# Down's 64-row tile as two column groups in plain fp32, with half rows moved and six weight buffers

**Profile.** The page is one execution under the profiler, slowest core; times in us unless marked ns, Lnnn a source line. Parts: engine busy times, 40 slices in busy tenths (PEclk is TensorE's granted clock), DMA queues, the critical chain, the costliest instruction groups (busy, mean ns, idle before and its releaser), DMA issues.

```text
span 2345.0 us, 57873 instructions
## 1 busy us (share of the span) xinstructions
PE 2244.9 (96%) x21300; PEld 1994.8 (85%) x21300; DVE 1652.4 (70%) x4183; ACT 1496.0 (64%) x4302; POOL 1470.1 (63%) x1949
## 2 busy tenths in 40 slices
PE   5999999999999999999999999969999999999999
PEld 5888888888888888888888888858898989889897
DVE  4788778887888788888887888766555555554543
ACT  2777777777777777777877777754444444444442
POOL 5556755765666656675675576447666667676663
PEclk8999999999999999999999999979999999999999
DMA  6555655655665665565575566646665656566661
GB/s 164 118 136 124 182 131 135 170 145 124 160 157 129 147 174 123 137 176 138 124 183 133 133 164 154 142 133 227 207 221 171 222 179 215 188 202 196 191 210 56
DMA packets 349915, 376.46 MB, mean 161 GB/s; under 512 B 169663, under 2 KB 235327, under 8 KB 347585
## 3 DMA queue, kind: packets, MB, share of 16 engines
q1 hardware_dynamic: 327616, 322.52, 51.5%
q0 software_dynamic: 22016, 50.24, 6.4%
HBM read 196.50 MB, written 88.23 MB: 121 GB/s over the span
## 4 chain that ended last, share of the span: by engine, by line
PE 67%; SPq 10%; DVE 9%; DMA 5%; issue 4%; ACT 3%; POOL 1%; POOLq 0%; DVEq 0%; ACTq 0%
PE p_score L529 9%; PE p_turn L529 9%; SPq L1366 9%; PE p_proj L293 9%; PE p_proj L551 8%; PE p_turn L382 7%; PE p_proj L303 6%; DVE prob L915 4%; PE p_score L368 4%; PE p_att L403 4%; PE p_att L551 4%; DMA sum_rows<-res 2%; DMA q_land<-stage 2%; PE p_misc L502 2%; DVE xt L833 1%
## 5 line engine op out<-in xcount | busy, mean ns | idle before, releaser
L915 DVE CUSTOM_DVE_ANT_0 prob<-p_score,mask 128x384 f32<-128x384 f32 x768 | 578.0, 831 | 138.2 <-PE p_score L368 135.3
L648 ACT ACTIVATE prob<-prob,neg_max 128x384 f32<-128x384 f32 (+1 forms) x1024 | 595.2, 582 | 16.6
L382 PE MATMUL p_turn<-ident,prob 128*128 128x128 f32 x2816 | 431.0, 277 | 9.7 <-ACT prob L648 6.7
L293 PE MATMUL p_proj<-xt,wt 128*128 128x256 f32 x3072 | 395.8, 284 | 9.3 <-DVE xt L833 7.3
L293 PEld LDWEIGHTS p_proj<-xt,wt 128*128 128x128 f32 x3072 | 386.2, 191 | 16.6 <-issue 16.6
L368 PE MATMUL p_score<-ks,qn 96*128 96x384 f32 (+1 forms) x1024 | 342.4, 390 | 29.1 <-DVE row_max L915 19.7
L382 PEld LDWEIGHTS p_turn<-ident,prob 128*128 128x128 f32 x2816 | 330.1, 141 | 41.1 <-ACT prob L648 8.9
L662 ACT ACTIVATE probT<-p_turn 128x512 f32<-128x512 f32 x448 | 261.9, 585 | 133.6 <-PE p_turn L382 133.3
L1194 POOL CAST qn<-q_land 96x1024 fp32r<-96x1024 f32 x128 | 258.3, 2019 | 0.1
L1181 POOL CAST stage<-stage 128x256 fp32r<-128x256 f32 x256 | 101.6, 397 | 249.1 <-ACT stage L617 247.9
L727 ACT ACTIVATE wsplit<-wraw 128x2048 fp32r<-128x2048 f32 x96 | 180.0, 1908 | 119.3 <-PE p_att L551 118.4
(11 more groups left out here) (135 smaller groups left out, 4044.4 us busy)
## 6 DMA issues: line engine op xcount, KB each, us to landing
q_land<-stage SPq DMA_DIRECT2D x512, 64.0 KB, 2.0
ks<-stage SPq DMA_DIRECT2D x512, 64.0 KB
wraw<-in_L_ffn_w_gate SPq DMA_DIRECT2D x32, 1024.0 KB, 5.7
wraw<-in_L_ffn_w_up SPq DMA_DIRECT2D x32, 1024.0 KB, 6.7
wraw<-in_L_ffn_w_down SPq DMA_DIRECT2D x32, 1024.0 KB, 5.2
res<-in_L_attn_x SPq DMA_DIRECT2D x64, 256.0 KB, 3.3
sum_rows<-res SPq DMA_DIRECT2D x64, 256.0 KB, 2.7
xn_rows<-xn SPq DMA_DIRECT2D x64, 256.0 KB, 3.0
```

Source lines behind the costliest of these rows:

```text
L293: m = e.matmul(p_proj[:, r, 0:QT], wt[:, which, a, k, f * P:(f + 1) * P], xt[:, b, k, :], start=i == 0, stop=i == 3 * KT - 1)
L382: m = e.transpose(p_turn[:, n % 2, g * P:(g + 1) * P], prob[:, (s * QH + g) % SR, jj * P:(jj + 1) * P], ident[:])
L648: a = e.activation(prob[:, slot, 0:wd], prob[:, slot, 0:wd], ACT.Exp, bias=neg_max[:, par, T, g:g + 1], scale=SCALE, accum_out=row_sum[:, ...
L915: e.tensor_tensor_reduce(prob[:, slot, 0:CH * wd].rearrange("p (t c) -> p c t", c=CH), p_score[:, g % 2, 0:CH * wd].rearrange("p (c t) -> ...
```

**Old kernel.**

| | before |
|---|---|
| median of 3 runs | 2349.13 us (2337.09 to 2351.58) |
| the profiled execution: its own time | 2346.76 us |
| its span in the trace | 2345.0 us |
| TensorE matmul, weight load | 2244.9 us (96%), 1994.8 us (85%) |
| VectorE, ScalarE, GpSimd | 1652.4 (70%), 1496.0 (64%), 1470.1 us (63%) |
| DMA, mean rate | 376.46 MB, 161 GB/s |

**Task.**

```python
C = int(math.ceil(CAPACITY_FACTOR * T / E))      # 1.25 * 8192 / 32 = 320
...
buf = jnp.zeros((E * C + 1, H), dtype=x.dtype).at[slot].set(xt)
buf = buf[:E * C].reshape(E, C, H)
g = jnp.einsum('ech,ehf->ecf', buf, w_gate)
u = jnp.einsum('ech,ehf->ecf', buf, w_up)
y = jnp.einsum('ecf,efh->ech', jax.nn.silu(g) * u, w_down)
out_tok = y.reshape(E * C, H)[jnp.clip(slot, 0, E * C - 1)]
out_tok = jnp.where(accepted[:, None], out_tok * gate[:, None], 0.0)
return (xt + out_tok).reshape(B, S, H)
```

**Patch.** Down's 64-row tile is no longer made of fp32r parts: it is eight matmuls in plain fp32, of the hidden values and the weights as loaded. The left 256 columns of its y go to partitions 0 to 63, the right 256 to partitions 64 to 127, each by a column group of 64 of TensorE. Its y, the base it adds to and the scatter are then 128 half-rows of 256 elements, with a list of half-row numbers made once. The hidden values are kept for a whole expert, and split for 256 rows rather than 320. There are six weight buffers for four, `xg` lies ahead of them, and a weight buffer of Down also waits for the Down that reads it.

```diff
-    RW = 4
+    RW = 6
+    RE = 4
...
+    out_half_rows = out.rearrange("b s (h e) -> (b s h) e", h=2)
...
-        hid = sb("hid", [P, 2, CAP])
-        hparts = sb("hparts", [P, 2, KT, CAP], F32R)
+        hid = sb("hid", [P, 2, KT, CAP])
+        hparts = sb("hparts", [P, 2, KT, LAST * P], F32R)
...
-                    for j in range(3 * KT):
-                        f, (a, b) = j // 3, TERMS[j % 3]
-                        w.wait_ge(s_hhi, x_ * KT + f + 1)
-                        w.wait_ge(s_hlo, x_ * KT + f + 1)
-                        m = e.matmul(ybank[n % 3][0:wd, :], hparts[:, a, f, r * P:r * P + wd],
-                                     wsplit[:, i % RS, b, f, :], start=j == 0, stop=j == 3 * KT - 1)
+                    if r == LAST:
+                        for f in range(KT):
+                            for h in range(2):
+                                m = e.matmul(ybank[n % 3][h * wd:(h + 1) * wd, 0:HALF],
+                                             hid[:, x_ % 2, f, r * P:r * P + wd],
+                                             wraw[:, i % RW, f, h * HALF:(h + 1) * HALF],
+                                             start=f == 0, stop=f == KT - 1, skip_group_check=True)
+                    else:
...
-                e.activation(hparts[:, 0, f, :], hid[:, n % 2], ACT.Copy).then_inc(s_hhi, 1)
+                e.activation(hparts[:, 0, f, :], hid[:, x_ % 2, f, 0:LAST * P], ACT.Copy).then_inc(s_hhi, 1)
...
-                if n >= 2:
-                    w.wait_ge(s_hhi, n - 1)
+                w.wait_ge(s_down, NR * (x_ - 1))
...
+                e.indirect_dma_start(
+                    out=yb[:, x_ % 2, LAST, 0:HALF], out_offset=None, in_=out_half_rows[:, :],
+                    in_offset=bass.IndirectOffsetOnAxis(ap=half_row_of[:, x_:x_ + 1], axis=0),
+                    bounds_check=2 * TOK - 1, oob_is_err=False).then_inc(s_yb[x_ % 2], 16)
...
                     if kind == 2:
                         w.wait_ge(s_eloP, before + 1)
+                        w.wait_ge(s_down, NR * (before + 1))
...
-            for i in range(RW):
+            for i in range(RE):
                 load_w(i)
             step(NS - 1)
-            load_w(RW)
             step(NS)
-            load_w(RW + 1)
-            step(NS + 1)
-            load_w(RW + 2)
-            for s in range(NS + 2, LAST_STEP):
+            w.wait_ge(s_masked, NS * QH)
+            w.wait_ge(s_pout, 2 * KT * NQ)
+            w.wait_ge(s_tabturn, 1)
+            for i in range(RE, RW):
+                load_w(i)
+            for s in range(NS + 1, LAST_STEP):
```

More of the change, by code:

```diff
@@ L56, in build @@
     NR = -(-CAP // P)
-    RW = 4
+    RW = 6
+    RE = 4
     RS = 4
     wide_of = [min(P, CAP - r * P) for r in range(NR)]
+    HALF, LAST = E // 2, NR - 1
+    assert wide_of[LAST] == P // 2
     SCALE = float(D) ** -0.5
@@ L113, in build @@
         gate_of = sb("gate_of", [P, NR, NX])
+        half_row_of = sb("half_row_of", [P, NX], U32)
+        which_half = sb("which_half", [P, 1])
         ident = sb("ident", [P, P])
@@ L180, in build @@
                    ao[:, 4:8, :].rearrange("p t e -> p (t e)")]
-        tab_rows = q_land[0:NX, :, :].bitcast(F32).rearrange("n c t -> n (c t)")[:, 0:2 * CAP]
+        tab_rows = q_land[0:NX, :, :].bitcast(F32).rearrange("n c t -> n (c t)")[:, 0:2 * NR * P]
         c1.close()
+        xg = sb("xg", [P, 2, NR, E])
         wraw = sb("wraw", [P, RW, KT, FF])
-        xg = sb("xg", [P, 2, NR, E])
         yb = sb("yb", [P, 2, NR, E])
@@ L240, in build @@
             1, 2, 3, 5, 6, 8, 9, 11, 13, 15, 16, 17, 18)
-        N_CONST = 25
+        N_CONST = 27
         turn_banks = [p_turn[:, 0, :], p_turn[:, 1, :], p_score[:, 0, :], p_score[:, 1, :]]
@@ L483, in turn_table @@
             def turn_table():
-                w.wait_ge(s_tabin, 16)
+                w.wait_ge(s_tabin, 32)
                 w.wait_ge(s_add, 2 * NQ - 1)
@@ L488, in turn_table @@
                     for v in range(2):
-                        m = e.transpose(p_misc[0:wide_of[r], (2 * r + v) * NX:(2 * r + v + 1) * NX],
-                                        rows[:, r * P:r * P + wide_of[r], v], ident[0:NX, 0:NX])
+                        m = e.transpose(p_misc[:, (2 * r + v) * NX:(2 * r + v + 1) * NX],
+                                        rows[:, r * P:(r + 1) * P, v], ident[0:NX, 0:NX])
                 m.then_inc(s_tabturn, 1)
@@ L539, in down @@
                     n = NR * x_ + r
-                    split_done(i)
+                    if r == 0:
+                        split_done(i)
                     if n >= 3:
@@ L546, in down @@
                         w.wait_ge(s_vadd, TPQ * NQ)
-                    for j in range(3 * KT):
-                        f, (a, b) = j // 3, TERMS[j % 3]
-                        w.wait_ge(s_hhi, x_ * KT + f + 1)
-                        w.wait_ge(s_hlo, x_ * KT + f + 1)
-                        m = e.matmul(ybank[n % 3][0:wd, :], hparts[:, a, f, r * P:r * P + wd],
-                                     wsplit[:, i % RS, b, f, :], start=j == 0, stop=j == 3 * KT - 1)
+                    if r == LAST:
[6 more added lines that the diff above has]
+                    else:
+                        for j in range(3 * KT):
+                            f, (a, b) = j // 3, TERMS[j % 3]
+                            w.wait_ge(s_hhi, x_ * KT + f + 1)
+                            w.wait_ge(s_hlo, x_ * KT + f + 1)
+                            m = e.matmul(ybank[n % 3][:, :], hparts[:, a, f, r * P:(r + 1) * P],
+                                         wsplit[:, i % RS, b, f, :], start=j == 0, stop=j == 3 * KT - 1)
                     m.then_inc(s_down, 1)
@@ L985, in table_out @@
                 for r in range(NR):
[L986 to L989, removed]
+                    e.tensor_copy(token_of[:, r, :], p_misc[:, 2 * r * NX:(2 * r + 1) * NX])
+                    e.tensor_copy(gate_of[:, r, :], p_misc[:, (2 * r + 1) * NX:(2 * r + 2) * NX])
+                e.tensor_scalar(half_row_of[:], p_misc[:, 2 * LAST * NX:(2 * LAST + 1) * NX], 2.0, which_half[:, 0:1],
+                                ALU.mult, ALU.add).then_inc(s_token, 1)
             def attention_done():
@@ L1027, in hidden @@
                 w.wait_ge(s_up, n + 1)
-                if n >= 2:
-                    w.wait_ge(s_hhi, n - 1)
-                e.tensor_tensor(hid[:, n % 2], sg[:, n % 2], p_turn[:, n % 2, 0:CAP], ALU.mult).then_inc(s_hid, 1)
+                w.wait_ge(s_down, NR * (x_ - 1))
+                e.tensor_tensor(hid[:, x_ % 2, f], sg[:, n % 2], p_turn[:, n % 2, 0:CAP],
+                                ALU.mult).then_inc(s_hid, 1)
                 w.wait_ge(s_hhi, n + 1)
-                e.tensor_tensor(hparts[:, 1, f, :], hid[:, n % 2], hparts[:, 0, f, :].bitcast(F32),
+                e.tensor_tensor(hparts[:, 1, f, :], hid[:, x_ % 2, f, 0:LAST * P], hparts[:, 0, f, :].bitcast(F32),
                                 ALU.subtract).then_inc(s_hlo, 1)
@@ L1038, in y_out @@
                 for r in range(NR):
-                    wd = wide_of[r]
                     n = NR * x_ + r
+                    part = slice(0, HALF if r == LAST else E)
                     w.wait_ge(s_down, n + 1)
                     w.wait_ge(s_yb[x_ % 2], 16 * NR * (x_ // 2 + 1))
-                    e.scalar_tensor_tensor(out=yb[0:wd, x_ % 2, r, :], in0=ybank[n % 3][0:wd, :],
-                                           scalar=gate_of[0:wd, r, x_:x_ + 1], in1=yb[0:wd, x_ % 2, r, :],
+                    e.scalar_tensor_tensor(out=yb[:, x_ % 2, r, part], in0=ybank[n % 3][:, part],
+                                           scalar=gate_of[:, r, x_:x_ + 1], in1=yb[:, x_ % 2, r, part],
                                            op0=ALU.mult, op1=ALU.add).then_inc(s_y, 1)
@@ L1123, in pool_program @@
                                  pattern=[[-1, CH], [-CH, 3 * TT]], channel_multiplier=1))
+            made(e.memset(which_half[:], 1.0))
             made(e.memset(ones2[:], 1.0))
@@ L1134, in pool_program @@
             made(e.memset(n_out[:], float(S - 3 * P)))
+            made(e.affine_select(out=which_half[:], in_=which_half[:], compare_op=ALU.is_ge, fill=0.0, base=-P // 2,
+                                 pattern=[[0, 1]], channel_multiplier=1))
             w.wait_ge(s_const, done)
@@ L1278, in gather_base @@
                     w.wait_ge(s_ys[x_ % 2], 16 * NR * (x_ // 2))
-                for r in range(NR):
-                    wd = wide_of[r]
+                for r in range(LAST):
                     e.indirect_dma_start(
-                        out=yb[0:wd, x_ % 2, r, :], out_offset=None, in_=out_rows[:, :],
-                        in_offset=bass.IndirectOffsetOnAxis(ap=token_of[0:wd, r, x_:x_ + 1], axis=0),
+                        out=yb[:, x_ % 2, r, :], out_offset=None, in_=out_rows[:, :],
+                        in_offset=bass.IndirectOffsetOnAxis(ap=token_of[:, r, x_:x_ + 1], axis=0),
```

(29 more changed lines are left out.)

**Effect.** Faster: a run takes 0.85% less time than it did.

| | before | after |
|---|---|---|
| median | 2345.18 us (6 runs, 2337.09 to 2351.58) | 2323.68 us (6 runs, 2319.83 to 2327.18) |
| the profiled execution: its own time, its span | 2346.76, 2345.0 us | 2322.2, 2320.4 us |
| TensorE matmul, weight load | 2244.9, 1994.8 us | 2220.7 (96%), 1972.7 us (85%) |
| VectorE, ScalarE, GpSimd | 1652.4, 1496.0, 1470.1 us | 1635.5 (70%), 1493.9 (64%), 1479.4 us (64%) |

The ratio is 0.9915, with a 95% interval from 0.9897 to 0.9933: 21.5 us faster.

A forecast was written before the change was run, and what follows sets the result against it. TensorE was taken to bound the second stage. Saving 0.83 us for each of 32 experts gave 27 us, perhaps 32 us with less fixed cost per matmul; the forecast was 2320 us, range 2303 to 2348.

The forecast's parts named there:

- TensorE is the limit, and what is taken from other engines is off the path: Second stage, from about 1590 us: TensorE busy 100.00 of 100 us; work taken from VectorE and ScalarE doesn't move the end.
- Four passes, side by side in column groups, read off the attention's plain-fp32 matmuls: Down's 64-row tile: plain fp32 takes four passes, groups run side by side; a pair of 256 columns takes 0.48 us.
- 1.93 us for the tile in place of 2.76, so 0.83 us per expert and 27 us: Down's 64-row tile: four pairs take 1.93 us instead of 2.76, saving 0.83 us for each of 32 experts, 27 us.
- 2320 us, with 0.58 for faster by over 1%: Whole kernel: 2320 us, range 2303 to 2348; chances 0.58 faster by over 1%, 0.29 within 1%, 0.13 slower.
- Slower if the two groups take turns, 2385 us: Down's 64-row tile: eight matmuls take 3.9 us, 1.1 us more per expert, kernel about 2385 us; slower had 0.13.
- No new wait; the six buffers "only load earlier": Experts' stage: six weight buffers only load earlier, the stage transition stays nearly as it was, GpSimd has a third free.

**Why the prediction was right, and by how much it missed.**

The kernel became 21.5 us faster (2345.18 to 2323.68) because the 64-row tile of Down runs as pairs of matmuls side by side on two halves of TensorE's columns, while TensorE is the limit of the experts' stage: 1.87 us for the tile where it was 2.76. Two runs show that it is this. With the same eight matmuls in the order in which neighbours share a half, and all else of the change kept, the tile takes 2.79 us and the kernel 2348.11 us; with plain fp32 in one group, the tile takes 3.58 us and the kernel 2373.97 us. From one Down to the next an expert takes 23.77 us before and 23.09 us after; 32 times the difference is 21.8 us.

- **TensorE is the limit, and what is taken from other engines is off the path.** Right. With the six buffers, the new order of loads and the hidden values kept for an expert, but Down as before, the kernel took 2345.10 us, 0.9992 times the kernel before (0.9979 to 1.0005). The shorter splits and the half-rows were all there when only the order of the eight matmuls was altered, and the kernel took 2348.11 us.
- **Four passes, side by side in column groups, read off the attention's plain-fp32 matmuls.** Right. In one group a matmul of 512 columns takes 0.86 us, as long as four passes of 0.216 would; the pairs of the changed kernel do 512 columns in 0.43 us. A row of another stage, of the same type but in four groups of 32 columns, was a good price for the pace.
- **1.93 us for the tile in place of 2.76, so 0.83 us per expert and 27 us.** The mis-sized term. The tile itself is even shorter, 1.87 us, but the period of an expert fell by 0.68 us only (23.77 to 23.09). Two errors partly cancel here. The steady pace is better than the prediction's: eight pairs of records at 0.216 us are 1.73 us, 1.03 less than before, which would be 33 us for 32 experts. The trace of the kernel before had this pace: in the attention product that the price was taken from, four records start every 0.109 us, so 0.22 us for four matmuls, where the whole row of 1.45 us gave 0.24. Against it stand the two ends, which the sum left out: there the weight load no longer runs ahead, and the ends together take 0.34 us (0.14 in the tile, 0.20 in the products beside it), 11 us for 32 experts. With 128 columns in place of 64 in the plain-fp32 matmuls of one group the ends cost nothing (24.45 us for an expert against 24.79), so it is not the price of fp32 alone. It is not that of 64 columns alone either: the fp32r tile of 64 columns in the kernel before shows no such pause. It is paid where plain fp32 on half the columns stands between products on all of them; why, no run shows.
- **2320 us, with 0.58 for faster by over 1%.** The time lies 3.7 us above it, but the gain is 0.85%, within 1%, to which the prediction gave 0.29. The lost ends make up the difference between about 1.4% (33 us) and that. That the time came so near is in part luck: the forecast took 29 us off 2349.13 us, the median of the three first runs of the kernel before, and six have 2345.18. The gain was 7.6 us too large, and the high start hid 4 of them.
- **Slower if the two groups take turns, 2385 us.** That did not come about in this order of matmuls. Where it was forced by the order, the loss was less than that (2.79 us for the tile, 2348.11 us for the kernel), since TensorE still overlaps the end of the first group with the start of the second.
- **No new wait; the six buffers "only load earlier".** Right for the time, wrong for the reason to have them. With four, a Gate weight can't be fetched until Down has read its raw weight; its late split holds up Silu on ScalarE and the hidden values on VectorE, TensorE waits some 2.8 us per expert and then runs a product at the lower clock, and the kernel takes 2462.22 us.

**What to carry to other kernels.**

Where TensorE is the limit and an operand is 64 columns wide, two column groups nearly halved a plain-fp32 product here (1.87 us against 3.58), but only with neighbours in the queue that alternate between the groups (2.79 us without). Count the ends: each block of half-width plain-fp32 matmuls cost 0.34 us here, a third of the 1.03 us that its pace saved, so few long blocks should be better than many short ones, which was not tried. An operand that is read raw by TensorE holds its buffer until the product is done, and this has to be paid for in buffers before the gain is seen.

**What the runs showed of the hardware.**

- A plain-fp32 matmul of 512 columns in one group took 0.86 us, two records of 0.43 us in the trace, where fp32r took 0.23 us. In two column groups the records of both start some 7 ns apart (16 in 1.87 us).
- Matmuls of the second group start before those of the first, earlier in the queue, are through: in the kernel with the groups in turn, 16 records took 2.79 us where one after the other they would take 3.46.
- A change from fp32r to plain fp32 on all 128 columns cost nothing that the trace shows (24.45 us for an expert, 0.68 more than before, as the longer matmuls alone would make it); one to plain fp32 on 64 columns and back cost 0.34 us (24.79). Twelve fp32r matmuls on 64 columns between others on 128 show no pause (2.76 us, 0.23 each).
- In the kernel with four buffers TensorE waited 2.61 us; the granted clock was still 1.00 in the first microsecond of work behind it, then 0.50 (1.2 GHz) from 2002 to 2005 us, then 1.00 again. The Up product at 0.50 took 3.02 us instead of 1.92.
